# Feature-major linear and top layers with the root applied after layer 1, and a unit's inner products ahead of the next unit's projection

### Which function is being tuned?

```python
y = layer_norm(einsum("bnd,ed->bne", e, Ws), gs, bs)      # e: 512 x 26 x 64, gathered
y = layer_norm(einsum("bne,pn->bep", y, Wsi), gsi, bsi)    # 32 mixed rows per sample, E = 128
T = concat([layer_norm(dense @ Wd.T, gd, bd)[:, None], y.swapaxes(1, 2)], axis=1)  # 33 x 128
Z = einsum("bnd,bmd->bnm", T, T)
Zflat = Z[:, TRIL_I, TRIL_J]                               # 528 pairs
out = layer_norm(Zflat @ Wl.T, gl, bl)                     # 512 features, 384 of them used
h = relu(concat([out[:, :384], dense], 1) @ W_top1 + b_top1)   # 512
h = relu(h @ W_top2 + b_top2)                              # 256
return h @ W_top3                                          # 1
```

### Which lines change?

The linear layer's operands are swapped: 128-feature slices of its weights are stationary and the samples are streamed, so output features lie on partitions, in the layout that layer 1 reads; the three transposes are gone. The weights have their mean over output features taken out beforehand, so the layer norm needs no mean. The sum of squares is taken by four matmuls with a matrix of ones, which leaves it on every partition. The root's reciprocal is applied after layer 1 (`scale_h1`), and the dense part, which now holds the bias, is added there by VectorE (`add_hd`); one ReLU covers the block. `Zs` and `Zt` are laid out by halves of a block. A block's late work begins one step earlier (`LINEAR`). In a step, `inner(t - 1)` stands ahead of `project(t)`, where it stood after `norms(t + 1)`. Scaling of `w1_g` moves from VectorE to ScalarE.

The diff, cut to its core:

```diff
-LINEAR = BU + 2
+LINEAR = BU + 1
+
+PS = BS // 2
+
+EARLY, ALL = 12, FLIN // P * CW
...
-        Zs = sb("Zs", [PROJ, 2, 7 * CW, BS])
-        Zt = sb("Zt", [P, BLOCKS, CW, BS])
-        zstat = sb("zstat", [P, 6])
-        zmv = sb("zmv", [P, 2])
-        zsd = sb("zsd", [P, 1])
-        zr = sb("zr", [P, 1])
-        zn = sb("zn", [P, FOUT])
-        zT = sb("zT", [P, FOUT])
+        Zs = sb("Zs", [PROJ, 2, 2, 7 * CW, PS])
+        Zt = sb("Zt", [P, BLOCKS, 2, CW, PS])
...
         def z_places(u, gq):
-            b, lo = u // BU, 2 * US * (u % BU) + GQ * gq
-            return (Zs[:, b % 2, 0:COLS, lo:lo + GQ].rearrange("p c s -> p s c"),
-                    psZ[gq * PROJ:(gq + 1) * PROJ, 0:GQ * COLS].rearrange("p (s c) -> p s c", s=GQ))
+            b, lo = u // BU, 2 * US * (u % 2) + GQ * gq
+            bank = psZ if u < UNITS - 1 else psU
+            return (Zs[:, b % 2, u % BU // 2, 0:COLS, lo:lo + GQ].rearrange("p c s -> p s c"),
+                    bank[gq * PROJ:(gq + 1) * PROJ, 0:GQ * COLS].rearrange("p (s c) -> p s c", s=GQ))
 
         def relay(queue, b, q, lo, hi, landed):
 
-            queue.dma_start(Zt[BASE[q]:BASE[q] + ROWS[q], b, :, lo:hi],
-                            Zs[FIRST[q] - 1:PROJ, b % 2, CW * q:CW * (q + 1), lo:hi]).then_inc(landed, 16)
+            queue.dma_start(Zt[BASE[q]:BASE[q] + ROWS[q], b, lo:hi, :, :],
+                            Zs[FIRST[q] - 1:PROJ, b % 2, lo:hi, CW * q:CW * (q + 1), :]).then_inc(landed, 16)
...
             def linear(b, lo, hi):
                 if lo == 0:
-                    pe.wait_ge(d_zt[b], (7 if b < LAST else 10) * 16)
-                    if b == LAST:
-                        pe.wait_ge(d_zt_act, 2 * 16)
-                        pe.wait_ge(d_zt_pool, 2 * 16)
-                    if b == 0:
+                    pe.wait_ge(d_zt[b], 7 * 16)
+                    if b:
+                        pe.wait_ge(y_copied, b)
+                    else:
                         pe.wait_ge(x1_ready, 1)
                         pe.wait_ge(m_kept, 1)
-                    else:
-                        pe.wait_ge(h1_ready, b)
-                for jj in range(lo, hi):
-                    mm = pe.matmul(psW[:, :], Zt[0:KL, b, jj, :], wl_g[0:KL, jj, :], start=(jj == 0),
-                                   stop=(jj == CW - 1))
-                if hi == CW:
+                for n in range(lo, hi):
+                    f, jj = n // CW, n % CW
+                    mm = pe.matmul(psW[:, f * BS:(f + 1) * BS], wl_g[0:KL, jj, f * P:(f + 1) * P],
+                                   Zt[0:KL, b, :, jj, :], start=(jj == 0), stop=(jj == CW - 1))
+                if hi == ALL:
                     mm.then_inc(W_done, 1)
 
-            def turn(b):
-                pe.wait_ge(z_normed, b + 1)
+            def variance(b):
+                pe.wait_ge(W_squared, b + 1)
                 if b:
-                    pe.wait_ge(h2_ready, b)
+                    pe.wait_ge(h1_scaled, b)
                 else:
                     pe.wait_ge(bz_ready, 1)
+                for f in range(FLIN // P):
+                    mm = pe.matmul(psH[:, 0:BS], ones_sb[:, :], z_sq[:, f * BS:(f + 1) * BS], start=(f == 0),
+                                   stop=(f == FLIN // P - 1))
+                mm.then_inc(W_summed, 1)
...
+            def top1(b, f, to):
                 for k in range(KZ):
-                    mm = pe.transpose(psH[:, k * P:(k + 1) * P], zn[:, k * P:(k + 1) * P], eye_sb)
-                mm.then_inc(z_tr, 1)
-
-            def layer1(b, lo, hi):
-                if lo == 0:
-                    pe.matmul(psW[:, :], eye_sb, hd[:, :, b * BS:(b + 1) * BS], start=True, stop=False,
-                              skip_group_check=True)
-                    pe.wait_ge(zT_ready, b + 1)
-                    if b == 0:
-                        pe.wait_ge(w1_ready, 1)
-                for f in range(lo, hi):
-                    for k in range(KZ):
-                        mm = pe.matmul(psW[:, f * BS:(f + 1) * BS], w1_g[:, k, f * P:(f + 1) * P],
-                                       zT[:, k * BS:(k + 1) * BS], start=False, stop=(k == KZ - 1),
-                                       skip_group_check=True)
-                if hi == K1:
-                    mm.then_inc(h1_done, 1)
+                    mm = pe.matmul(to, w1_g[:, k, f * P:(f + 1) * P], zT[:, k * BS:(k + 1) * BS], start=(k == 0),
+                                   stop=(k == KZ - 1))
+                return mm
+
+            def layer1(b):
+                pe.wait_ge(zT_ready, b + 1)
+                pe.wait_ge(W_sd, b + 1)
+                if b == 0:
+                    pe.wait_ge(w1_ready, 1)
+                for f in range(K1):
+                    mm = top1(b, f, psH[:, f * BS:(f + 1) * BS])
+                mm.then_inc(h1_done, 1)
...
             def last_block():
+                pe.wait_ge(d_zt[LAST], 10 * 16)
+                pe.wait_ge(d_zt_act, 2 * 16)
+                pe.wait_ge(d_zt_pool, 2 * 16)
+                pe.wait_ge(Z_kept, 4 * UNITS)
+                pe.wait_ge(sT_ready, UNITS)
+                for f in range(FLIN // P):
+                    for jj in range(CW):
+                        mm = pe.matmul(psL[f // 2][:, f % 2 * BS:(f % 2 + 1) * BS], wl_g[0:KL, jj, f * P:(f + 1) * P],
+                                       Zt[0:KL, LAST, :, jj, :], start=(jj == 0), stop=(jj == CW - 1))
+                    if f % 2:
+                        mm.then_inc(W_f[f // 2], 1)
+
+                def sums_of_squares(g):
+                    pe.wait_ge(sq_f[g], 1)
+                    for f in (2 * g, 2 * g + 1):
+                        mm = pe.matmul(psV[:, 0:BS], ones_sb[:, :], z_sq[:, f * BS:(f + 1) * BS], start=(f == 0),
+                                       stop=(f == FLIN // P - 1), skip_group_check=True)
+                    return mm
+
+                sums_of_squares(0)
+                pe.wait_ge(zT_f[0], 1)
+                pe.wait_ge(zT_f[1], 1)
                 pe.wait_ge(B_added, 2 * UNITS)
-                for f in range(K1):
-                    pe.matmul(psF[f][:, 0:BS], eye_sb, hd[:, f, LAST * BS:], start=True, stop=False)
-                linear(LAST, 0, CW)
-                layer2(LAST - 1)
+                top1(LAST, 0, psF[0][:, 0:BS])
+                sums_of_squares(1).then_inc(W_summed, 1)
+                top1(LAST, 1, psF[0][:, BS:2 * BS]).then_inc(h1_f[0], 1)
+                top1(LAST, 2, psF[1][:, 0:BS])
+                top1(LAST, 3, psF[1][:, BS:2 * BS]).then_inc(h1_f[1], 1)
...
                 mix(t)
                 if t + 1 < UNITS:
                     transposes(t + 1)
+                if late and j == 0 and b:
+                    output(b - 1)
+                if t:
+                    inner(t - 1)
                 project(t)
                 if t + 1 < UNITS:
                     norms(t + 1)
-                if t:
-                    inner(t - 1)
+                if late and j == 1:
+                    linear(b, EARLY, ALL)
                 if t == 0:
                     dense_part(3)
                 if t == 1:
                 if t == 2:
                     bias_part()
                 if late and j == 0:
-                    linear(b, 0, 2)
+                    linear(b, 0, EARLY)
                 if late and j == 1:
-                    linear(b, 2, CW)
-                    if b:
-                        layer2(b - 1)
+                    variance(b)
                 if late and j == 2:
-                    turn(b)
-                    layer1(b, 0, 1)
+                    layer1(b)
                 if late and j == 3:
-                    layer1(b, 1, K1)
-                    if b:
-                        output(b - 1)
+                    layer2(b)
 
             for t in range(UNITS):
                 step(t)
             inner(UNITS - 1)
-            output(LAST - 2)
-            turn(LAST - 1)
-            layer1(LAST - 1, 0, K1)
+            layer2(LAST - 1)
             last_block()
...
+            def keep_zT(b):
+                act.wait_ge(W_done, b + 1)
+                if b:
+                    act.wait_ge(h1_done, b)
+                act.activation(zT[:, :], psW[:, 0:FOUT], ACT.Copy).then_inc(zT_ready, 1)
+
+            def squares_w(b):
+                act.wait_ge(W_done, b + 1)
+                if b:
+                    act.wait_ge(W_summed, b)
+                act.activation(z_sq[:, :], psW[:, :], ACT.Square).then_inc(W_squared, 1)
+
             def deviation_w(b):
-                act.wait_ge(W_mv, b + 1)
+                act.wait_ge(W_summed, b + 1)
                 if b:
                     act.wait_ge(W_recip, b)
-                act.activation(zsd[:, :], zmv[:, 1:2], ACT.Sqrt, bias=eps_c[:, :]).then_inc(W_sd, 1)
-
-            def keep_zT(b):
-                act.wait_ge(z_tr, b + 1)
-                if b:
-                    act.wait_ge(h1_done, b)
-                act.activation(zT[:, :], psH[:, 0:FOUT], ACT.Copy).then_inc(zT_ready, 1)
```

(209 more changed lines are left out.)

66 lines of the change are left out of this document (35 added, 31 removed).

### What did one profiled run look like?

The page is one execution under the profiler, slowest core; times in us unless marked ns, Lnnn a source line. Parts: engine busy times, 40 slices in busy tenths (PEclk is TensorE's granted clock), DMA queues, the critical chain, the costliest instruction groups (busy, mean ns, idle before and its releaser), DMA issues.

```text
span 185.2 us, 4383 instructions
## 1 busy us (share of the span) xinstructions
PE 145.6 (79%) x1693; PEld 98.2 (53%) x1693; DVE 127.3 (69%) x297; ACT 99.6 (54%) x233; POOL 106.1 (57%) x111
## 2 busy tenths in 40 slices
PE   0099786999976674899894988799499979599995
PEld 0094453426845354366454655466267635476674
DVE  6199659695987679496987579596949597800322
ACT  3013326474858467376747597583838676612041
POOL 0787877787878777778777777787772000040000
PEclk9999999999997999569999999999999999969999
DMA  6813716141111123111111311111121001030000
GB/s 157 279 34 57 278 21 198 25 139 29 30 25 28 22 55 73 25 29 30 21 32 21 96 35 27 26 28 25 26 64 47 5 2 37 5 36 0 0 0 0
DMA packets 6891, 9.58 MB, mean 52 GB/s; under 512 B 3923, under 2 KB 4056, under 8 KB 6743
## 3 DMA queue, kind: packets, MB, share of 16 engines
q0 software_dynamic: 3504, 3.46, 9.9%
q1 hardware_dynamic: 2845, 5.08, 8.7%
q10 hardware_dynamic: 522, 0.77, 1.7%
HBM read 8.01 MB, written 0.00 MB: 43 GB/s over the span
## 4 chain that ended last, share of the span: by engine, by line
POOL 46%; PE 24%; issue 17%; ACT 5%; DVE 4%; DMA 3%; ACTq 0%; DVEq 0%
POOL g_sb L239 45%; PE psW L323 5%; PE psW L347 4%; PE psH L361 3%; PE psB L293 2%; PE psZ L305 2%; DMA ids_sb<-in_ids 2%; PE psU L281 2%; ACT Zs L562 2%; DMA g_sb<-in_table,row_id 1%; DVE B L719 1%; PE psG L266 1%; ACT U L528 1%; PE psB L388 1%; DVE qA L697 1%
## 5 line engine op out<-in xcount | busy, mean ns | idle before, releaser
L239 POOL DMA_INDIRECT g_sb<-in_table,row_id x104 | 103.4, 994 | 31.7 <-issue 31.4
L562 ACT ACTIVATE Zs<-psZ 32x264 f32<-32x264 f32 x62 | 38.0, 613 | 1.1
L719 DVE TENSOR_TENSOR B<-psB,bias 128x512 f32<-128x512 f32 x32 | 20.6, 685 | 25.0 <-PE psB L293 25.0
L534 ACT ACTIVATE sqB<-B 128x512 f32<-128x512 f32 x32 | 19.6, 631 | 22.1 <-DVE B L719 22.1
L281 PE MATMUL psU<-wsi_x,g_sb 128*128 128x192 f32 (+4 forms) x128 | 21.9, 315 | 10.4 <-DVE g_sb L712 7.9
L281 PEld LDWEIGHTS psU<-wsi_x,g_sb 128*128 128x128 f32 x128 | 19.5, 194 | 16.3 <-DVE g_sb L712 12.6
L737 DVE TENSOR_TENSOR T<-B,rB 128x512 f32<-128x512 f32 x32 | 22.2, 694 | 1.1
L293 PE MATMUL psB<-U,ws_g 64*128 64x512 f32 x64 | 19.7, 694 | 3.7 <-ACT U L528 3.7
L726 DVE TENSOR_REDUCE ssB<-sqB 128x16 f32<-128x512 f32 x32 | 21.6, 678 | 0.1
L266 PEld LDWEIGHTS psG<-gram,sT 128*128 128x128 f32 x104 | 13.4, 198 | 13.5 <-ACT sT L515 10.8
L323 PE MATMUL psW<-wl_g,Zt 127*128 127x512 f32 x40 | 19.5, 623 | 0.4 <-ACT h1T L583 0.4
(11 more groups left out here) (128 smaller groups left out, 190.3 us busy)
## 6 DMA issues: line engine op xcount, KB each, us to landing
g_sb<-in_table,row_id POOLq DMA_INDIRECT x104, 2.5
wl_sb<-in_wl SPq DMA_DIRECT2D x1, 1280.0 KB, 5.7
w_sb<-in_w SPq DMA_DIRECT2D x2, 512.0 KB, 5.3
w_sb<-in_w SPq DMA_DIRECT2D x1, 768.0 KB, 4.3
small_sb<-in_small SPq DMA_DIRECT2D x1, 615.5 KB, 6.4
dense_sb<-in_dense ACTq DMA_DIRECT2D x1, 512.0 KB, 3.6
Zt<-Zs SPq DMA_DIRECT2D x3, 80.0 KB
Zt<-Zs SPq DMA_DIRECT2D x3, 70.0 KB
```

What stands on the lines that cost most here:

```text
L239: pool.indirect_dma_start(g_sb[:, k, h * DSP:(h + 1) * DSP], None, table, bass.IndirectOffsetOnAxis(row_id[:, 2 * k + h:2 * k + h + 1], 0) ...
L534: act.activation(sqB[:, h, :], B[:, h, :], ACT.Square).then_inc(B_squared, 1)
L562: act.activation(to, product, ACT.Copy).then_inc(Z_kept, 1)
L719: dve.tensor_tensor(B[:, h, :].rearrange("p (s j) -> p s j", j=PROJ), psB[h][:, :].rearrange("p (s j) -> p s j", j=PROJ), bias[:, :].rearr ...
```

### How long did it take before?

| | |
|---|---|
| time, median of 3 runs | 186.15 us (185.29 to 186.32) |
| profiled execution | 187.04 us, its span 185.2 us |
| TensorE (PE) busy | 145.6 us, 79% of the span |
| VectorE (DVE) busy | 127.3 us, 69% |
| ScalarE (ACT) busy | 99.6 us, 54% |
| GpSimd (POOL) busy | 106.1 us, 57% |
| chain that ended last | POOL 46%, PE 24%, issue 17%, ACT 5%, DVE 4%, DMA 3% |

### What did the forecast say?

Gathers bound the kernel up to 117.7 us, then the steps' round over TensorE, ScalarE and VectorE, then the tail. Terms 2.5 - 3.3 - 1.2 + 0.5 = -1.5 us gave 184.6 us, range 180.5 to 189.5.

### Did it help?

Change in run time: +8.9%.

The changed kernel took 202.3 us (median of 10 runs, 201.02 to 204.3), the kernel before 185.35 us in runs on the same chip: a ratio of 1.0886 (95% interval 1.0834 to 1.0937). It is 17 us slower.

A forecast was written before the change was run, and what follows sets the result against it.

The forecast's parts named there:

- The stall: At the linear layer, wanted a step earlier than before: TensorE waits up to 2 us for the relay.
- 6.3 us expected: A relay needs about 6.3 us from its start until its traffic ends near 141.3 us.
- Counting only from 117.7 us: Up to 117.7 us the gathers set the pace; losses were counted from there to the last products.
- 2.5 us lost: In the steps from 117.7 us to the last products, the change loses 2.5 us.
- a ring as described: In each step, products precede the projection, so the next projection waits for the last normalised tile: 8.1 us against 7.3.
- The tail: Behind the last products: gains of 3.3 and 1.2 us, less 0.5 us for a low clock.
- third block's layer 1 leaving the path: In the tail, it no longer precedes the last linear layer, which could start 3.3 us sooner without the steps' loss.
- the late root: Behind the last linear layer's start: applying the root late, with no transposes, saves another 1.2 us.
- less 0.5 us: In the tail: 0.5 us taken off the gain for a low clock after the wait.
- The other side: New order and relay stall cost their 2 us in every block, linear layer at low clock: near 190 us.

### Why was the prediction wrong?

**The main cause.** The changed kernel starts a block's linear layer one step after the block's last unit, when the relay of its products from 32 to 127 partitions has not landed. TensorE takes its list in order, so it stands, and the next unit stands behind it; three of the fifteen steps, counted from projection to projection, took 12.1 to 13.8 us. With that wait alone taken away (the linear layers read a tile of zeros) the kernel took 188.82 us instead of 202.3, and its ratio to the kernel before went from 1.0886 to 0.9999. With the earlier start alone undone, and the real data read, these steps took 8.6 to 8.9 us and the kernel 192.48 us, ratio 1.0308: the tail loses there what the early start had given it.

**The stall: mechanism right, size wrong.** The prediction expected a stall "of up to 2 us" at the linear layer and counted it once. It came in each of the three blocks whose linear layer lies among the steps, and those steps were 3.0, 5.5 and 4.0 us longer than with the wait taken away, 12.5 us together, and 12.0 us longer than with the start put back. Two parts make it up. TensorE waited 10.6 us for the relay in three waits. It then ran the linear layer mostly at the lower clock level: 4.36, 5.40 and 4.57 us for 24 pieces that took 2.84 us with no wait ahead of them (granted clock 0.66, 0.51 and 0.59 across them, 1.00 with the wait taken away). That is some 5.8 us, though ahead of the first of them the clock was low already (0.69 from 72.0 to 80.9 us). The sum is above 12.5 because part of it falls into time in which TensorE would have waited for scaled rows; in the third block these were ready only at 158.12 us. The relay was estimated a little short: 6.3 us expected, up to the end of its traffic, and 7.3 to 8.2 us found until TensorE was let go.

**Counting only from 117.7 us: the step that failed most.** The prediction took the gathers as the pace up to there, so that nothing lost earlier would count, and arrived at 2.5 us lost to the last products. At the projection of step 11, where the kernel before stood at 118.04 us, the changed kernel stood at 135.85: 17.8 of the 21.5 us were gone before the stretch that was counted; from there to the last products kept, 4.2 us were lost, where 2.5 were counted. The gathers were not the pace there any more: the chain that ended last left them at about 30 us, where before it left them at 117.7, and they ended at 138.35 us, no later than before (139.98). Gathers absorb a loss only if the engines can catch up. One unit's gathers take 8.3 us (101.3 us busy and 31.4 us issue over 16 units), and an unstalled step of the changed kernel 8.6 to 8.8 us: there was nothing to catch up with, so each stall stayed.

**The order: a ring as described, but not the main cost.** With the inner products ahead of the projection, the prediction made a step 8.1 us by projection, normalised tile, products, projection, against 7.3 before. That 7.3 was the shortest of the last ten steps of the kernel before; on average they took 8.47 us. The ring was there: the next projection began 1.1 us after the last tile of the unit, and the steps took 8.6 us. In the kernel before, this order alone cost 5.7% (197.44 us, ratio 1.0569). In the changed kernel, putting the order back showed no clear gain while the wait for the relay stood (202.43 against 202.3 us): the first five steps gained 4.95 us and the next ten lost 3.5, the tail 1.9. With the wait gone it bought about 1%, some 2 us (ratio 0.9999 to 0.9898); in the profiled executions the gain lies in the first five steps (48.01 to 43.41 us). The clock has its part in these. From 45 to 75 us the granted clock of the changed kernel was 0.69, and mixes took 2.5 us there where they take 1.3. The kernels without the wait and with the start put back hold the same instructions in the first five steps and took 48.01 and 45.69 us at clocks of 0.67 and 0.89, against 49.58. So up to 3.9 of the 7.5 us that the changed kernel lost there come and go between executions of the same instructions, and what the order costs there is known only roughly. What made the clock fall there, why the later steps stayed near 8.5 us in either order with the wait gone, and what holds them there, was not tried.

**The tail: right way, sized too small.** The prediction gave it 3.3 us for the third block's layer 1 leaving the path and 1.2 us for the late root, less 0.5 us, so 4.0. From the last projection to the end the kernel took 26.97 us instead of 32.75, 5.8 us less. With the start of the late work put back by one step, the tail took 32.81 us, layer 1 there partly at the low clock (4.43 against 2.94 us). So the earlier start is what gains in the tail, and it is also what loses in the steps: the same constant sets both. Part of the gain also goes with the order (28.82 and 28.93 us with the inner products put back), and no run shows the late root's 1.2 us by itself.

**The other side was named and priced too low.** The prediction's own counter-case was the relay stall and the order in every block with the linear layer at the low clock, at 190 us. That is what happened, at 202 us; it should have been the main case, since nothing in the trace said why a stall in one block should not come in each. Without the stall the feature-major layers are no loss: with the wait taken away and the order put back, the kernel took 185.06 us, ratio 0.9898.

### What carries over to other kernels?

When work that waits for a transfer is moved earlier on an engine that runs in order, lay out in time when the transfer lands in every round of the loop, and price the wait as the time the whole loop stands, with the low clock behind it (here 12 us in three steps). Do not write off losses in a stretch that another engine paces unless the steps behind it are shorter than that pace. Where only the last round gains from an earlier start, the start could differ for that round alone; that was not tried.

### What did the runs show of the hardware?

- A wait of 3.58 us on TensorE cost nearly half as much again behind it: the following linear layer took 4.57 us at a granted clock of 0.59, against 2.84 us at 1.00 with no such wait.
- Of the 7.3 to 8.2 us of a relay of seven DMAs on one queue, 4.8 to 5.2 us went by until the seventh issue began (each took 0.6 to 1.2 us), and 2.5 to 3.1 us from there to its landing. From 155.0 to 158.7 us the DMA engines were busy for 0.21 of the time.
- VectorE's reciprocal of 128x128 took 0.95 us, where the multiplication of 128x512 by its result, out of PSUM, took 0.69 us.
